# Idle places of TensorE filled in one-core audio kernel, and the product with w_proj put behind the first half of the next tile's scores

## The chip, the core and the metric

The kernel runs on one core of a Trainium2 chip. The metric is device time in microseconds: the median of three runs of the whole kernel. TensorE (PE) multiplies matrices, VectorE (DVE) and ScalarE (ACT) do the elementwise work, GpSimd (POOL) does some of it and issues the indirect DMAs, SyncE (SP) issues the other DMAs. Each engine works through its own list of instructions in order and waits on semaphores for the others.

## The reference

The input x has 64 sequences of 125 frames with 192 channels (C). All arithmetic is float32.

```python
h = sum(softmax(pairs of frames @ w_tok) * pairs of frames)      # 64 x 62 tokens
a = layernorm(h)
q, k, v = split(a @ w_qkv + b_qkv); q = q / 4                    # 12 heads of 16
s = q @ k.T for each head; s = mix heads(s, w_l) + b_l
p = mix heads(softmax(s), w_w) + b_w
h = h + (p @ v) @ w_proj + b_proj
n = layernorm(h)                                                 # 3968 tokens
score = sigmoid(n @ gate_weight.T)                               # 16 experts
each expert takes its 496 best tokens:  out = silu(x Wg.T) * (x Wu.T) @ Wd.T, times the score
shared = silu(n Ws_g.T) * (n Ws_u.T) @ Ws_d.T                    # on all tokens
result = h + scatter_add(expert outputs) + shared
```

## The kernel before

**Stage 1, attention.** Two sequences (124 tokens) make a tile; there are 32 tiles (TILES). A software pipeline runs steps i = -3 to 34, written out by hand for each engine (functions `step`). In step i, TensorE works on tile i (scores in two halves by `mixed_scores`, L1273, then the transposes of the softmax, L1390), on tile i+1 (`hnT` transposes L1321, q and k, v), on tile i+2 (product with w_tok), on tile i-1 (attention times values L1382, its transposes L1398, the product with w_proj) and on tile i-2 (transposes of the second normalised rows L1347, the product with w_gate). Nearly all products go through one helper, so they share line L1264. The product with w_proj needs `oT`, which ScalarE copies out of PSUM (L731) after the transposes L1398; it is the last thing in a step, with the 16-column product with w_gate between the transposes and it. VectorE adds its result to h at the head of its own next step (L896), and the statistics, the greatest scores of both halves (L873), the second normalisation (L846, `row`), the softmax (L881, L927, L933), the scaled keys `ks` (L858), the first stage of tile i+2 (L944 and after), the scaled values (L369) and `hn` (L846) follow in that order. GpSimd computes the other part of `ks` (L534), half of the values (L369) and the powers for both normalisations. The first two steps also copy a row of biases into `ks` on VectorE (L853).

`busy` (L1267) issues matmuls whose result nobody reads, on the identity matrix; three calls stand at the kernel's start and between its first steps.

**Stage 2, shared expert.** All tokens in 8 groups of 496. A group has three pairs of products (gate and up, `shared_in`) and `shared_down`. ScalarE applies Silu (L665), VectorE multiplies (L888). The first group's products are spread over steps 32 and 33, where the attention pipeline empties (`first_shared`). In groups 1 to 4, 13 rounds of a search for each expert's threshold run on VectorE between the products (`try_steps`, L988; `keep_steps`, L1000), each with a small sum over partitions on TensorE (L1488). ROUNDS says how many rounds fall to which group. Groups 5 to 7 carry the making of the index lists.

**Stage 3, experts.** Each of the 16 experts has six blocks (`expert_in`, ten matmuls each). Weights and inputs are split into a high part on ScalarE (`split_high` L765, `split_down` L778, `x_high` L784) and a low part on VectorE (`split_low` L1137 and L1143, `x_low` L1150). The weights of expert e+1 are split while expert e is computed. They come by three DMAs of SP's queue (L427 to L429, `load_in`), 768 and twice 384 KB; ScalarE waits until all three have landed. A block may start when the product of Silu and up (L1202) of the block two before it is done. `expert_down` (L1579, L1581) multiplies with the third matrix, for the last expert after all its six blocks are complete; GpSimd scatters the results in four pieces.

Of the kernel before, what the change touches and what calls it, by code (L numbers as in the profile page):

```python
# [57 lines left out]
ROUNDS = (4, 3, 3, 3)  # L58
# [42 lines left out]
def audio_tower(nc, xT, xp, w_tok, w_qkv, b_qkv, w_l, b_l, w_w, b_w, w_proj, b_proj,  # L101
# [4 lines left out]
    with ExitStack() as ctx:  # L106
# [133 lines left out]
        ps_oT = bank[7][0:HC, 0:KC * SP_].rearrange("p (k n) -> p k n", k=KC)  # L240
# [409 lines left out]
        def _(act):  # L650
# [10 lines left out]
            def shared_silu(n, b):  # L661

                act.wait_ge(sh_g_mm, n + 1)
                count_ge(act, sh_act, n - 1)
                nc.scalar.activation(silu[b][:], ps_g[b][:, 0:GT], ACT.Silu).then_inc(sh_silu, 1)  # L665
# [15 lines left out]
            def step(i, par):  # L681
# [44 lines left out]
                if live(i, -1):  # L726
# [31 lines left out]
            for n in range(FC_SH * FIRST_GROUP, FC_SH * IDS_GROUP):  # L758
                shared_silu(n, n % 2)
# [39 lines left out]
            def expert(e, p, last=False):  # L799
# [4 lines left out]
                if not last:  # L804
# [15 lines left out]
            x_high(0, 0)  # L820

# [4 lines left out]
            expert(0, 0)  # L826
# [8 lines left out]
        def _(dve):  # L835
# [54 lines left out]
            def step(i, par):  # L890
# [16 lines left out]
                if live(i, 1):  # L907
# [4 lines left out]
                                      ALU.add).then_inc(hsum_ready, 1)  # L912
                if live(i, 0):
# [343 lines left out]
        def _(pe):  # L1257
# [396 lines left out]
```

## Time and profile before

| quantity | value |
|---|---|
| time, median of three runs | 881.18 us (880.25 to 882.47) |
| time of the profiled execution | 880.75 us |
| its span, first to last instruction | 878.3 us |
| mean granted TensorE clock | 0.973 of full speed |
| TensorE busy | 839.2 us |
| VectorE, GpSimd, ScalarE busy | 648.2, 472.0, 414.4 us |

Times within the profile count from the first instruction. The attention pipeline takes the stretch up to about 396 us, the shared expert and the routing up to about 523 us, the experts the rest. A granted clock of 1.00 is 2.4 GHz, 0.50 is 1.2 GHz.

### The profile page before, as it was taken

The numbers are of one execution on the slowest core, as the hardware profiler recorded it, in microseconds if no ns is written. First come the engines' busy times: TensorE is split into PE (matmuls) and PEld (weight loads), VectorE is DVE, ScalarE is ACT, GpSimd is POOL, SyncE is SP. The second block draws the span as 40 slices with busy tenths as digits, with TensorE's granted clock in tenths as the row PEclk, the third lists the DMA queues.
The fourth block names the chain that finished last, engine by engine and source line by source line (L and its number), as shares of the span: only waits on it lengthen the run. The fifth ranks groups of instructions, "written<-read, shape, count | busy, mean of one in ns | idle before, by whom it ended". The sixth has DMA issues, their size and how long they took to land.

```text
span 878.3 us, 16054 instructions
## 1 busy us (share of the span) xinstructions
PE 839.2 (96%) x4954; PEld 640.6 (73%) x4954; DVE 648.2 (74%) x1377; ACT 414.4 (47%) x1228; POOL 472.0 (54%) x389
## 2 busy tenths in 40 slices
PE   7899999999999999888999998999999999999993
PEld 3566666666666666555656777898988888888883
DVE  4678888888888888826767537888888787788862
ACT  2456666666666666521111216555555555555530
POOL 3456666666666666600000042576666677677664
PEclk9589999999999999999999999999999999999998
DMA  4521111111111111000010056566665555666532
GB/s 100 133 63 45 49 45 47 47 45 46 48 44 47 45 47 28 11 10 22 19 34 20 18 122 168 125 139 138 139 138 137 135 135 138 148 147 152 97 29 22
DMA packets 70671, 68.59 MB, mean 78 GB/s; under 512 B 34319, under 2 KB 58640, under 8 KB 70609
## 3 DMA queue, kind: packets, MB, share of 16 engines
q1 hardware_dynamic: 29442, 54.82, 22.8%
q0 software_dynamic: 40960, 12.99, 10.7%
q8 instruction: 31, 0.51, 0.2%
q14 instruction: 32, 0.25, 0.1%
q10 hardware_dynamic: 206, 0.01, 0.0%
HBM read 55.08 MB, written 12.44 MB: 77 GB/s over the span
## 4 chain that ended last, share of the span: by engine, by line
PE 85%; issue 6%; DVE 3%; ACT 2%; POOL 2%; DMA 1%; POOLq 0%; DVEq 0%; SPq 0%; ACTq 0%
PE bank L1264 58%; PE bank L1579 8%; PE bank L1382 6%; PE bank L1581 4%; PE bank L1390 2%; PE bank L1533 1%; ACT oT L731 1%; PE bank L1321 1%; PE bank L1270 1%; POOL vs L369 1%; PE bank L1521 1%; PE bank L1398 1%; PE bank L1347 1%; DMA xp_in<-in_xp 1%; DVE ks L858 0%
## 5 line engine op out<-in xcount | busy, mean ns | idle before, releaser
L624 POOL DMA_INDIRECT out_h<-base,idx_s x64 | 142.7, 2230 | 76.7 <-DVE base L1194 47.6
L790 ACT ACTIVATE silu<-bank 128x496 f32<-128x496 f32 x96 | 56.1, 585 | 127.7 <-PE bank L1264 127.0
L1579 PE MATMUL bank<-w_down,act_hi 128*124 128x384 f32 x384 | 109.9, 357 | 2.2 <-DVE act_lo L1209 2.2
L1202 DVE TENSOR_TENSOR act_sh<-silu,bank 128x496 f32<-128x496 f32 x96 | 64.3, 670 | 58.9 <-PE bank L1264 51.0
L1264 PE MATMUL bank<-ks,qT 128*64 128x372 f32 (+3 forms) x512 | 98.2, 504 | 2.9 <-issue 1.8
L1581 PE MATMUL bank<-w_down,act_lo 128*124 128x192 f32 x384 | 96.6, 252 | 0.0
L534 POOL TENSOR_TENSOR ks<-kT,mix_in 64x1488 f32<-64x1488 f32 x32 | 85.3, 2666 | 20.4 <-ACT kT L703 19.8
L605 POOL DMA_INDIRECT xg<-rows_scratch,idx_g x56 | 73.6, 1315 | 29.4 <-issue 27.5
L1264 PE MATMUL bank<-x_hi,w_hi 128*128 128x496 f32 x192 | 75.8, 395 | 3.0 <-DVE act_sh L1202 1.7
L1264 PE MATMUL bank<-x_hi,w_lo 128*128 128x496 f32 x192 | 74.7, 389 | 0.0
L1264 PE MATMUL bank<-x_rem,w_hi 128*128 128x496 f32 x192 | 74.3, 387 | 0.0
L1264 PE MATMUL bank<-x_lo,w_hi 128*128 128x496 f32 x192 | 74.3, 387 | 0.0
L1264 PE MATMUL bank<-x_rem,w_lo 128*128 128x496 f32 x192 | 73.9, 385 | 0.0
L1579 PEld LDWEIGHTS bank<-w_down,act_hi 128*124 128x124 f32 x384 | 70.9, 185 | 3.1 <-DVE act_lo L1209 2.6
L589 POOL DMA_INDIRECT xg<-rows_scratch,idx_all x8 | 10.6, 1325 | 116.1 <-issue 116.1
L1581 PEld LDWEIGHTS bank<-w_down,act_lo 128*124 128x124 f32 x384 | 72.1, 188 | 0.5
L1382 PE MATMUL bank<-vs,probT 128*64 128x192 f32 (+1 forms) x768 | 72.4, 340 | 0.0
L797 ACT CAST act_hi<-act_sh 128x496 fp32r<-128x496 f32 x96 | 57.7, 601 | 28.3 <-DVE act_sh L1202 28.3
L369 POOL TENSOR_TENSOR vs<-v_sb,mix_out 128x1152 f32<-128x1152 f32 x32 | 69.4, 2168 | 0.0
L1209 DVE TENSOR_TENSOR act_lo<-act_sh,act_hi 128x496 fp32r<-128x496 f32 x96 | 64.8, 675 | 4.0 <-ACT act_hi L797 0.9
L1382 PEld LDWEIGHTS bank<-vs,probT 128*64 128x64 f32 (+1 forms) x768 | 52.9, 140 | 15.8 <-issue 7.9
L543 POOL TENSOR_TENSOR rstd<-stats,minus_half 124x1 f32<-124x1 f32 x32 | 17.5, 548 | 83.2 <-DVE stats L842 83.2
(170 smaller groups left out, 1917.9 us busy)
## 6 DMA issues: line engine op xcount, KB each, us to landing
raw_in<-in_w_main SPq DMA_DIRECT2D x16, 768.0 KB, 5.2
raw_in<-in_w_rem SPq DMA_DIRECT2D x32, 384.0 KB, 7.3
raw_down<-in_wd SPq DMA_DIRECT2D x16, 576.0 KB, 5.0
xT_in<-in_xT SPq DMA_DIRECT2D x32, 186.0 KB, 2.4
xp_in<-in_xp SPq DMA_DIRECT2D x32, 186.0 KB
rows_scratch<-row SPq DMA_DIRECT2D x32, 100.8 KB
out_h<-base SPq DMA_DIRECT2D x8, 372.0 KB
out_h<-base,idx_s POOLq DMA_INDIRECT x64, 7.0
```

The costliest lines, as they stand in the source:

```text
L369: return eng.tensor_tensor(vs[p][:, s, 0:PAIRS, :].rearrange("p j (g d) -> p j g d", d=HD), values.rearrange("p (g d) -> p g d", d=HD).uns ...
L534: pool.tensor_tensor(ks[p][0:REM, 1], kT[p][:].unsqueeze(1).to_broadcast([REM, HEADS, TT]), mix_in[0:REM, 1, :].unsqueeze(2).to_broadcast( ...
L605: pool.indirect_dma_start(out=xg[p][:, j, :], out_offset=None, in_=rows_dram, in_offset=bass.IndirectOffsetOnAxis(ap=idx_g[p][:, j:j + 1]. ...
L624: pool.indirect_dma_start(out=out_rows, out_offset=bass.IndirectOffsetOnAxis(ap=idx_s[p][:, j:j + 1].bitcast(U32), axis=0), in_=yo[p][:, j ...
L790: nc.scalar.activation(silu[f % 2][:], ps_g[f % 2][:, 0:CAP], ACT.Silu).then_inc(silu_ready, 1)
L797: nc.scalar.copy(act_hi[p][:, f, :], act_full[f % 2]).then_inc(act_hi_ready, 1)
L1202: dve.tensor_tensor(act_full[f % 2], silu[f % 2][:], ps_u[f % 2][:, 0:CAP], ALU.mult).then_inc(act_ready, 1)
L1209: dve.tensor_tensor(act_lo[p][:, f, :], act_full[f % 2], act_hi[p][:, f, :].bitcast(F32), ALU.subtract).then_inc(act_lo_ready, 1)
L1264: ins = nc.tensor.matmul(out, lhsT, rhs, start=(n == 0), stop=(n == len(pairs) - 1))
L1382: ins = nc.tensor.matmul(ps_o[at, :], probT[p][:, j, at], vs[p][:, s, j, :], start=(j == 0), stop=(j == PAIRS - 1))
L1579: nc.tensor.matmul(ps_y[j % 2][0:SLOTS, 0:2 * C], act_hi[p][:, f, slots], w_down[p][:, f].rearrange("p a c -> p (a c)"), start=(f == 0), s ...
L1581: ins = nc.tensor.matmul(ps_y[j % 2][0:SLOTS, C:2 * C], act_lo[p][:, f, slots], w_down[p][:, f, 0, :], start=False, stop=(f == FC_EXP - 1))
```

## The change

- The product with w_proj for tile i-2 (function `residual`) moves from the end of step i-1 to step i, behind the first half of tile i's scores; in the steps from 32 on it is the first thing of the step. ScalarE's two copies of `oT` become one.
- `busy` works on 256 columns in place of 512, in another bank; it is called with 8, 8 and 4 at the head (before: 4, 4 and 1 of twice the width), after step 0 with 3, and within steps 0 and 1 with 3 behind the first half of the scores.
- The gate product of the first shared chunk moves into step 31 (in the bank of the values), the other chunks of the first group move forward by a place, and the gate product of the second group's first chunk (n = 3) into step 33. ScalarE's Silu and VectorE's multiplications for them move likewise. The first search group gets three rounds in other places and the second group four.
- ScalarE and VectorE split the first two pieces (ScalarE: both halves) of expert 1's weights before expert 0 starts, instead of within it. `x_low` waits for its two inputs one by one.
- The last expert's third product starts when five of six blocks are complete, with the sixth chunk of its first two pieces behind (`last_down`).

```diff
-ROUNDS = (4, 3, 3, 3)
+ROUNDS = (3, 4, 3, 3)
...
+        ps_g_first = [bank[5]] + ps_g
...
@@ ScalarE
-                    for s in range(SEQS):
-                        ins = nc.scalar.copy(oT[p][0:HC, :, s * WIN:(s + 1) * WIN],
-                                             ps_oT[:, :, s * SECOND:s * SECOND + WIN])
-                    ins.then_inc(oT_ready, 1)
+                    nc.scalar.copy(oT[p][0:HC].rearrange("p k (s m) -> p k s m", s=SEQS),
+                                   ps_oT.rearrange("p k (s m) -> p k s m", s=SEQS)[:, :, :, 0:WIN]
+                                   ).then_inc(oT_ready, 1)
...
             for i in range(LEAD, LAST):
+                if i == TILES:
+                    shared_silu(0, 0)
+                if i == TILES + 1:
+                    shared_silu(1, 1)
+                    shared_silu(2, 0)
                 step(i, i % 2)
-                if i >= TILES:
-                    shared_silu(i - TILES, (i - TILES) % 2)
+            shared_silu(FC_SH, 1)
...
-            def expert(e, p, last=False):
+            def expert(e, p, first=False, last=False):
...
-                if not last:
+                if not first and not last:
                     split_high(e + 1, 1 - p, 0)
                     split_high(e + 1, 1 - p, 1)
...
             x_high(0, 0)
+            split_high(1, 1, 0)
+            split_high(1, 1, 1)
...
             split_down(0, 0)
-            expert(0, 0)
+            expert(0, 0, first=True)
@@ VectorE
+                if i >= TILES and i < TILES + 2:
+                    shared_act(i - TILES, i - TILES, 0, i - TILES)
                 if live(i, 0):
                     dve.wait_ge(s_mm, 2 * upto(i, 0))
                     greatest(par, 1)
...
-                if i >= TILES:
-                    shared_act(i - TILES, (i - TILES) % 2, 0, i - TILES)
+            shared_act(2, 0, 0, 2)
...
-                    if k // 2 < ROUNDS[g]:
+                    if g == 0 and k == 0:
+                        try_steps(0)
+                    if g == 0 and k in (2, 4, 6):
+                        keep_steps(k // 2 - 1)
+                    if g == 0 and k in (3, 5):
+                        try_steps(k // 2)
+                    if g > 0 and k // 2 < ROUNDS[g]:
...
             def x_low(e, p):
-                dve.wait_ge(x_hi_ready, 2 * e + 2)
+                dve.wait_ge(x_hi_ready, 2 * e + 1)
...
+                dve.wait_ge(x_hi_ready, 2 * e + 2)
                 dve.tensor_tensor(x_rem[p][REM:2 * REM], ps_x[1][0:REM, 0:CAP], x_rem[p][0:REM].bitcast(F32),
...
             shared_out(7, 1, 1)
+            split_low(1, 1, 0)
+            split_low(1, 1, 1)
             for piece in range(IN_PIECES, IN_PIECES + DOWN_PIECES):
                 split_low(0, 0, piece)
...
-                    if not last:
+                    if not last and not (first and piece < 2):
                         split_low(e + 1, 1 - p, piece)
@@ TensorE
-                    nc.tensor.matmul(bank[3].rearrange("p (a n) -> p a n", a=4), ident[:],
-                                     ident[:].unsqueeze(1).to_broadcast([128, 4, 128]), start=True, stop=True)
+                    nc.tensor.matmul(bank[7][:, 0:256].rearrange("p (a n) -> p a n", a=2), ident[:],
+                                     ident[:].unsqueeze(1).to_broadcast([128, 2, 128]), start=True, stop=True)
...
+            def residual(t, p):
+
+                pe.wait_ge(oT_ready, upto(t, 0))
+                if isinstance(t, int) and t == 0:
+                    pe.wait_ge(proj_loaded, 32)
+                count_ge(pe, res_seq, 3 * upto(t, -1))
+                product(ps_r, [(oT[p][0:HC + 1, 0, :], w_proj_sb[0:HC + 1, 0, :]),
+                               (oT[p][0:HC, 1, :], w_proj_sb[0:HC, 1, :])]).then_inc(r_mm, 1)
+
             def step(i, par):
+                if i >= TILES and live(i, -2):
+                    residual(i - 2, par)
                 if i == TILES:
 
                     pe.wait_ge(prob_ready, TILES)
-                    first_shared(0, True, False)
                     pe.wait_ge(probT_ready, TILES)
                     first_shared(0, False, True)
+                    first_shared(1, True, False)
                 if i == TILES + 1:
                     first_shared(1, False, True)
                     first_shared(2, True, False)
+                    shared_in(1, FC_SH, 1, 0, wsg_sb, ps_g, sh_g_mm)
...
                     mixed_scores(p, 0)
+                if i < TILES and live(i, -2):
+                    residual(i - 2, par)
+                if i == 0 or i == 1:
+                    busy(3)
...
                     mixed_scores(par, 1)
+                if i == TILES - 1:
+
+                    pe.wait_ge(v1_ready, TILES)
+                    pe.wait_ge(vs1_ready, TILES)
+                    pe.wait_ge(ffn_loaded, 64)
+                    first_shared(0, True, False)
...
-                if live(i, -1):
-                    t, p = i - 1, (par + 1) % 2
-                    pe.wait_ge(oT_ready, upto(t, 0))
...
-            busy(4)
+            busy(8)
             pe.wait_ge(tok_loaded, 16)
             for i in range(LEAD, LAST):
                 step(i, i % 2)
                 if i == LEAD + 1:
+                    busy(8)
+                if i == LEAD + 2:
                     busy(4)
-                if i == LEAD + 2:
-                    busy(1)
+                if i == 0:
+                    busy(3)
...
+            def first_search(k):
+                if k in (2, 4, 6):
+                    count_round(k // 2 - 1)
+
+            first_shared(2, False, True)
+            scores()
+            attention_read()
+            shared_group(FIRST_GROUP, first_search, turned=True)
+            for g in range(1, SEARCH_GROUPS):
...
-            expert_down(EXPERTS - 1, 1)
+            pe.wait_ge(down_lo_ready, DOWN_PIECES * EXPERTS)
+            pe.wait_ge(act_lo_ready, FC_EXP * EXPERTS - 1)
+            last_down(0, 0, FC_EXP - 1)
+            last_down(1, 0, 3)
+            pe.wait_ge(act_lo_ready, FC_EXP * EXPERTS)
+            last_down(0, FC_EXP - 1, FC_EXP)
+            last_down(1, 3, FC_EXP)
+            last_down(2, 0, FC_EXP)
+            last_down(3, 0, FC_EXP)
```

## Rows read from the trace of the kernel before

**Rows 1.** The page's first part: busy us, share of the span, instructions of each engine.

```profile
PE 839.2 (96%) x4954; PEld 640.6 (73%) x4954; DVE 648.2 (74%) x1377; ACT 414.4 (47%) x1228; POOL 472.0 (54%) x389
```

**Rows 2.** Stretches: length, busy us of each engine, granted clock, DMA share, GB/s.

```profile
21.00:25.00 4.00, 3.82 (x13) 1.57 (x13) 1.45 (x4) 2.11 (x13) 0.70 (x1) 0.53 0.88 220
...
45.00:49.00 4.00, 4.00 (x26) 2.71 (x27) 1.47 (x6) 0.41 (x2) 3.17 (x4) 0.56 0.65 145
...
372.50:376.50 4.00, 4.00 (x28) 3.00 (x25) 1.71 (x3) 0.59 (x2) 0.00 (x0) 0.57 0.00 0
```

**Rows 3.** Who waited for whom: us in total, times, longest us.

```profile
PEld bank L1264 <- ACT oT L731: 8.7, 31, 0.8
```

**Rows 4.** Timeline of one attention step: start, us, instruction, count, idle before and releaser.

```profile
203.10 0.62 PEld L1264 LDWEIGHTS bank<-w_proj_sb,oT 97*124 97x124 f32 x4 [0.26 <-ACT oT L731]
...
203.94 1.48 PE L1264 MATMUL bank<-ks,qT 128*64 128x372 f32 x8
...
204.76 0.35 DVE L896 TENSOR_TENSOR h_all<-h_all,bank 124x192 f32<-124x192 f32 x1
...
207.24 0.55 DVE L873 TENSOR_REDUCE minus_max<-bank 126x6 f32<-126x372 f32 x1 [0.59 <-PE bank L1264]
...
214.82 1.48 PE L1264 MATMUL bank<-ks,qT 128*64 128x372 f32 x8
...
215.34 0.37 DVE L846 TENSOR_SCALAR hn<-h_all,stats,rstd 124x192 f32<-124x192 f32 x1
```

**Rows 5.** Timeline of the first steps.

```profile
21.18 0.62 PE L1321 MATMUL bank<-ident,hn 124*96 124x124 f32 x2 [1.14 <-DVE hn L846]
...
27.71 2.66 POOL L534 TENSOR_TENSOR ks<-kT,mix_in 64x1488 f32<-64x1488 f32 x1 [2.10 <-ACT kT L703]
...
28.02 3.15 DVE L853 COPY ks<-bl_row 1x1488 f32<-1x1488 f32 x1
...
32.99 2.75 PE L1264 MATMUL bank<-ks,qT 128*64 128x372 f32 x8 [1.83 <-issue]
...
51.20 1.48 PE L1264 MATMUL bank<-ks,qT 128*64 128x372 f32 x8
```

**Rows 6.** Timeline from step 31 to the search's second round.

```profile
366.31 2.78 PE L1264 MATMUL bank<-ks,qT 128*64 128x372 f32 x16
...
371.59 0.42 PE L1347 MATMUL bank<-ident,row 124*96 124x124 f32 x2 [2.50 <-DVE row L846]
...
396.33 3.33 PE L1264 MATMUL bank<-hn2T,wsg_sb 96*128 96x496 f32 x4 [1.70 <-DVE act_sh L888]
...
403.64 0.36 PE L1488 MATMUL bank<-count,onehot_sum 128*128 128x3 f32 x2 [1.59 <-DVE picked L988]
...
407.97 1.91 PE L1264 MATMUL bank<-hn2T,wsg_sb 96*128 96x496 f32 x4
```

**Rows 7.** Timeline around expert 0, with SP's last issue of expert 1's weights.

```profile
515.76 0.60 SPq L429 DMA_DIRECT2D raw_in<-in_w_rem  x1
...
523.94 0.46 PE L1264 MATMUL bank<-x_hi,w_hi 128*128 128x496 f32 x1 [0.68 <-issue]
...
524.46 1.16 ACT L778 CAST w_down<-raw_down 128x1152 fp32r<-128x1152 f32 x1 [2.02 <-DVE base L1014]
...
527.06 0.67 DVE L1202 TENSOR_TENSOR act_sh<-silu,bank 128x496 f32<-128x496 f32 x1
...
530.00 2.86 ACT L765 CAST w_hi<-raw_in 128x1536 fp32r<-128x1536 f32 x2
...
535.72 0.50 PE L1264 MATMUL bank<-x_hi,w_hi 128*128 128x496 f32 x1 [1.73 <-DVE act_sh L1202]
...
541.09 0.47 PE L1264 MATMUL bank<-x_hi,w_hi 128*128 128x496 f32 x1 [0.62 <-issue]
```

**Rows 8.** The tile raw_in between 505 and 540 us: six loads, issue to landing.

```profile
DMA to landing us min/median/max: 5.3/10.2/14.2
```

**Rows 9.** Timeline of the last expert's third product.

```profile
859.22 0.44 PE L1579 MATMUL bank<-w_down,act_hi 128*124 128x384 f32 x1 [2.17 <-DVE act_lo L1209]
```

More of the change, by code:

```diff
@@ L664, in shared_silu @@
                 count_ge(act, sh_act, n - 1)
-                nc.scalar.activation(silu[b][:], ps_g[b][:, 0:GT], ACT.Silu).then_inc(sh_silu, 1)
+                gate = ps_g_first[0] if n == 0 else ps_g[b]
+                nc.scalar.activation(silu[b][:], gate[:, 0:GT], ACT.Silu).then_inc(sh_silu, 1)
             def exponentials_by_head(t, p):
@@ L751, in _ @@
             for i in range(LEAD, LAST):
+                if i == TILES:
[3 more added lines that the diff above has]
+                    shared_silu(2, 0)
                 step(i, i % 2)
-                if i >= TILES:
-                    shared_silu(i - TILES, (i - TILES) % 2)
+            shared_silu(FC_SH, 1)
             act.wait_ge(score_mm, 1)
             nc.scalar.activation(score[:], ps_score, ACT.Copy, bias=0.5, scale=0.5).then_inc(score_done, 1)
-            for n in range(FC_SH * FIRST_GROUP, FC_SH * IDS_GROUP):
+            for n in range(FC_SH * FIRST_GROUP + 1, FC_SH * IDS_GROUP):
                 shared_silu(n, n % 2)
@@ L1397, in step @@
                     for k in range(KC):
-                        ins = nc.tensor.transpose(ps_oT[:, k, :], o_sb[p][:, k * HC:(k + 1) * HC],
+                        ins = nc.tensor.transpose(ps_oT[:, k, 0:SP_], o_sb[p][:, k * HC:(k + 1) * HC],
                                                   ident[0:SP_, 0:SP_])
@@ L1454, in shared_down, with shared_group @@
                 ins.then_inc(sh_y_mm, 1)
-            def shared_group(g, slot):
+            def shared_group(g, slot, turned=False):
                 n, p = FC_SH * g, g % 2
                 b = n % 2
-                shared_in(g, n, b, 0, wsg_sb, ps_g, sh_g_mm)
+                if not turned:
+                    shared_in(g, n, b, 0, wsg_sb, ps_g, sh_g_mm)
                 slot(0)
@@ L1476, in shared_group, with count_round @@
                 slot(7)
-            for g in range(SEARCH_GROUPS):
+            def count_round(n):
+                if n == 0:
+                    pe.wait_ge(const_pool, CONSTS + TABLE_STEPS)
+                pe.wait_ge(counted, 3 * n + 3)
+                nc.tensor.matmul(ps_x[0][:, 8:11], onehot_sum[:], count[:], start=True,
+                                 stop=True).then_inc(count_sum, 1)
+            def first_search(k):
[6 more added lines that the diff above has]
+            for g in range(1, SEARCH_GROUPS):
                 def search(k):
-                    n = sum(ROUNDS[:g]) + k // 2
-                    if g == 0 and k == 0:
-                        scores()
-                        attention_read()
                     if k % 2 == 1 and k // 2 < ROUNDS[g]:
-                        if n == 0:
-                            pe.wait_ge(const_pool, CONSTS + TABLE_STEPS)
-                        pe.wait_ge(counted, 3 * n + 3)
-                        nc.tensor.matmul(ps_x[0][:, 8:11], onehot_sum[:], count[:], start=True,
-                                         stop=True).then_inc(count_sum, 1)
+                        count_round(sum(ROUNDS[:g]) + k // 2)
                 shared_group(FIRST_GROUP + g, search)
@@ L1583, in expert_down, with last_down @@
                     ins.then_inc(y_mm, 1)
+            def last_down(j, first, end):
+                if first == 0:
+                    pe.wait_ge(yo_ready, GROUP * (EXPERTS - 1) + (j - 1))
+                slots = slice(j * SLOTS, (j + 1) * SLOTS)
+                for f in range(first, end):
+                    nc.tensor.matmul(ps_y[j % 2][0:SLOTS, 0:2 * C], act_hi[1][:, f, slots],
+                                     w_down[1][:, f].rearrange("p a c -> p (a c)"), start=(f == 0), stop=False)
+                    ins = nc.tensor.matmul(ps_y[j % 2][0:SLOTS, C:2 * C], act_lo[1][:, f, slots],
+                                           w_down[1][:, f, 0, :], start=False, stop=(f == FC_EXP - 1))
+                if end == FC_EXP:
+                    ins.then_inc(y_mm, 1)
             def expert(e, p, first=False, last=False):
```

13 lines of the change are left out of this document (2 added, 11 removed).

## The prediction

> **What bounds the kernel now.** I read the page first, for the share of each engine: TensorE is busy 839.2 us of the span of 878.3, far ahead of VectorE [rows 1]. So a gain must come from its gaps, or from stretches where it is busy but slow. The stretches show the slow ones: the granted clock is at half from the stretch that begins at 21 us to the one that ends at 49 [rows 2], and from 372.5 to 376.5, behind a gap of 2.5 us, it averages 0.57 [rows 2, 6]. The list of waits then shows the one gap that repeats: 31 times TensorE's weight load for w_proj waits for ScalarE's copy of oT, 8.7 us in all [rows 3]. The timelines give the rest: gaps in the first two steps [rows 5], three between step 31 and the search [rows 6], three around expert 0 [rows 7], one before the last product [rows 9]. The reader should see in each that TensorE waits for a chain over other engines, and ask whether the chain or only the order is the limit.
>
> **The loop.** A step takes 214.82 - 203.94 = 10.88 us [rows 4]. The moved product lasts 203.94 - 203.10 = 0.84 in either place; its wait of 0.26 goes, since oT is ready a half of scores earlier. Some 29 steps gain: 29 x 0.26 = 7.5. What is late next? VectorE's addition (L896), at the head of its step, now waits for a product that follows 1.41 us of scores, and the greatest scores, hence the whole softmax, are queued behind it. I check the new ring. From the start of the product to L896 an estimated 0.96: 0.84, and about 0.1 until a reader starts. From L896 to the point where VectorE can take the second half's greatest: 207.24 - 0.59 - 204.76 = 1.89. From there to the end of hn 215.34 + 0.37 - 207.24 = 8.47, without a gap to squeeze. Then an estimated 0.06 to the transposes, which stand 0.84 behind the product's start. So a step can't be shorter than 0.96 + 1.89 + 8.47 + 0.06 - 0.84 = 10.54. TensorE's own new sum is 10.88 - 0.26 = 10.62. The slack is 0.08: it holds, but barely. I take 0.25 a step, **-7.3** (bounds 0, if VectorE takes all back, and -8.7, all waits of rows 3). The single copy of oT on ScalarE shortens a wait that has gone: nothing, and nothing if its cover is gone either, since it is shorter than the two it replaces.
>
> **The first steps.** Fillers at the head take the time of the old ones (8 of half the width for 4) and stand in a wait for DMA: nothing. Those behind steps -1 and 0 stand in gaps: the clock fell after two gaps, the second of 1.14 us before 21.18 [rows 5]. If they hold it, tile 0's second half of scores and q and k end about 1.4 us sooner. The next limit is a chain that fillers don't shorten: VectorE's bias copy (L853) ended at 28.02 + 3.15 = 31.17, just after GpSimd's product had ended at 27.71 + 2.66 = 30.37 [rows 5]; it had waited for it. With GpSimd some 2 us earlier, tile 1's scores start near 31.0 in place of 32.99. Step 1 took 51.20 - 32.99 = 18.2, all but its end at half clock; at full clock it should take the loop's 10.88 and an estimated 0.8 of waiting on the load behind it, 11.7. Together 2.0 + 6.5 = 8.5. But TensorE still idles before 31.0, by my estimate 2.3 us: it was 1.83 [rows 5], the work ahead of it ends some 2.5 sooner at the full clock, and the scores start 2.0 sooner. That is nearly the 2.5 behind which the clock fell at 372.5, a fall that cost 4.00 x (1 - 0.57) = 1.7 [rows 2]. I count one such fall here and leave 1.0 of it unhidden: **-7.5** (bounds -2.0, clock lost as before; -8.5). Where the clock is low anyway, the three fillers in step 1 last twice as long and could delay the transposes by about 1; that is within the bounds.
>
> **From step 31 to the search.** From step 31's scores to the search's second group chunk it is 407.97 - 366.31 = 41.66 us [rows 6]. The waits of 2.50 and 1.70, and one of 1.59 before the first count, get work moved into them: 5.8. Two falls of the clock, the one at 372.5 and one behind the gap of 1.70, for which I take the same price, cost 1.7 each: 3.4. Given back: the product with w_proj of tile 29 now lies within this stretch (0.84); the normalised rows of tile 29 are ready an estimated 1.6 later against the scores, because their sum waits for that product; and a search round moves to the next group (an estimated 0.3). 5.8 + 3.4 - 0.84 - 1.6 - 0.3 gives **-6.4** (bounds -3.0, both falls stay; -7.5). The Silu with its table load moves ahead of ScalarE's step 32: behind it is the copy of attention's result, which waits for a later product anyway; without that cover it would cost one Silu. The fourth round in group 2 costs what it saves in group 1.
>
> **Expert 0.** The split wait of x_low shortens the wait of 0.68 before 523.94 [rows 7] by about 0.5: VectorE starts one cast earlier. It queues nothing new. But ScalarE now has the two casts of expert 1's weights (2.86) ahead of the cast of w_down, and they wait for all three loads. The last was issued at 515.76, the slowest landing of the six loads is 14.2 [rows 8]: 515.76 + 14.2 = 529.96, just when the casts start in the trace (530.00). ScalarE is free for them from 524.46 - 2.02 = 522.44. So it would sit until 530.0 with w_down's cast, expert 0's first Silu, and through them VectorE's first product of Silu and up behind the wait. Casts to 532.9; from the start of w_down's cast to the end of the first such product 527.06 + 0.67 - 524.46 = 3.27: 536.1. TensorE's third block needs that product; two blocks last (541.09 - 0.62 - 535.72) = 4.75, a little less without the drain, so TensorE stands from 528.0 to 536.1. Four blocks and expert 1's transposes (an estimated 0.9) follow, 10.2 at full clock: 546.3, and 1.7 for a clock that falls in so long a gap: 548.0, in place of 541.09. VectorE's two early splits hide under ScalarE's second cast, and the wait of 1.73 goes. Net **+7.0** (bounds +9.5, a second stretch at half clock, and -0.8, loads early, below).
>
> **The end.** The last product starts after five of six blocks: bounds 0 and -2.17 [rows 9]. Only the order before the first piece changes and four scatters still follow one another: **-0.3**.
>
> **Sum.** -7.3 - 7.5 - 6.4 + 7.0 - 0.3 = -14.5. The profiled execution took 880.75 us, 2.45 more than its span and 0.43 less than the median of 881.18. 880.75 - 14.5 = 866.2; against the median 866.7. I say **866.5**. Changes below 0.3% (2.6 us) can't be told from none here.
>
> **Rivals.** *Weights in time.* The quickest of the six loads landed in 5.3 us [rows 8]; at that, the casts would run at 522.4 to 525.3, the first product would be ready at 528.6, the stall would be about 0.6, and the waits of 1.73 and 0.62 would go: the term is -0.8, the time 858.7. Against it: the gathers and the stores are as before in this stretch, and so the queue that these loads share. The Trainium skill (DMA: Bandwidth & Descriptors, Specifications) puts the limit from HBM for a core at about 358 GB/s; by that figure the 1.57 MB of the three loads take an estimated 4.4 us, ScalarE would not wait, and the sum would be that of this rival. The trace disagrees with it: 14.2 us for one of the loads alone [rows 8]. *Clock lost early.* The gap of 2.3 us and the next let the clock fall for several steps: the early term is -2.0, the time 872. For it speaks the fall at 372.5. *VectorE takes the loop.* The slack of 0.08 is used up by jitter and half or all of the loop's gain goes, the wait only having changed its place: 870 to 874. *Slower.* The same place, worse: L896's wait holds up greatest, exponentials and scaled keys, so that a step grows. It decides when a step exceeds 10.88 + (14.5 - 7.3)/29 = 11.13, that is when the ring is 0.6 longer than I read it; at 11.3 the time would be 880.75 - 7.2 + 29 x 0.42 = 885.7. Against it: every link is a row of the trace.
>
> **Chances.** Forecast 0.56; weights in time 0.20; clock lost early 0.12; loop's gain taken 0.08; slower 0.04. The forecast's own range, from its bounds taken together, is 861 to 872. For 8 in 10 I take in most of the first rival and the next two: 857.5 to 873.5. Faster by over 0.3%: 0.94; within 0.3%: 0.02; slower: 0.04.
>
> **What would show it.** In the changed kernel's profile: steps of 10.6 us and no wait of w_proj's weights for ScalarE in the loop; VectorE's wait before the second greatest near nothing. The third scores near 43 to 45 us and a clock of 1.00 for most of the stretch from 21 to 31. No gap above 1.7 us between step 31 and the search, clock whole. Before the first Silu of expert 0 a wait of ScalarE for raw_in of about 7 us, and a TensorE gap of about 8 with a half clock behind it. The forecast is wrong if that gap is absent, or if steps stay at 10.8.

## The result and the profile after

The changed kernel takes 873.48 us (median of 5 runs, 872.56 to 876.97) against 880.25 before: a ratio over the runs of 0.9942, 95% interval 0.9915 to 0.9969, so 5.1 us less (2.7 to 7.5; the two medians are 6.8 apart). The forecast was 866.5, 14.5 us less. The sign held; the gain is a third to a half of the forecast, and the time lies at the very end of the range. The profiled execution has a span of 871.7 us, 6.6 below the one before, and the mean clock rose from 0.973 to 0.987.

The page's first part, against [rows 1]: TensorE's busy time fell by 6.2 us, nearly all that the span lost, and VectorE's rose by 6.8.

```profile
PE 833.0 (96%) x4994; PEld 641.4 (74%) x4994; DVE 655.0 (75%) x1377; ACT 414.4 (48%) x1196; POOL 472.7 (54%) x389
```

The timeline of one step, against [rows 4] (code lines of this kernel: L903 was L896, L880 was L873, `row` and `hn` L853 were L846, `dT` L554 was L553, `ks` L865 was L858):

```profile
199.91 1.48 PE L1281 MATMUL bank<-ks,qT 128*64 128x372 f32 x8
...
201.31 0.92 PE L1281 MATMUL bank<-w_proj_sb,oT 97*124 97x192 f32 x4
...
202.27 0.35 DVE L903 TENSOR_TENSOR h_all<-h_all,bank 124x192 f32<-124x192 f32 x1 [0.37 <-PE bank L1281]
...
204.08 0.53 DVE L880 TENSOR_REDUCE minus_max<-bank 126x6 f32<-126x372 f32 x1
204.44 0.71 POOL L554 TENSOR_TENSOR dT<-xT_in 96x248 f32<-96x248 f32 x1
204.62 0.66 DVE L853 TENSOR_SCALAR row<-h_all,stats,rstd 124x192 f32<-124x192 f32 x1
...
205.33 0.42 PE L1386 MATMUL bank<-ident,row 124*96 124x124 f32 x2
...
205.77 0.47 ACT L681 ACTIVATE bank<-bank 126x372 f32<-126x372 f32 x1 [0.18 <-DVE bank L888]
...
206.14 0.36 ACT L699 COPY hn2T<-bank 96x248 f32<-96x248 f32 x1
...
206.65 0.89 PE L1281 MATMUL bank<-w_tok_sb,dT 96*124 96x192 f32 x4 [0.25 <-ACT hn2T L699]
```

The wait for `oT` is gone, as forecast. But the next scores start at 210.92: a step takes 210.92 - 199.91 = 11.01 us, longer than the 10.88 before and far from 10.62. `row` takes 0.66 in place of 0.37: it now runs beside GpSimd's `dT`. In the trace before it came just behind it:

```profile
206.93 0.71 POOL L553 TENSOR_TENSOR dT<-xT_in 96x248 f32<-96x248 f32 x1
...
207.70 0.37 DVE L846 TENSOR_SCALAR row<-h_all,stats,rstd 124x192 f32<-124x192 f32 x1
```

And TensorE has a new wait, 0.25 ahead of the product with w_tok. Of TensorE's waits for another engine the list of waits has it as the largest in total; these are three of them:

```profile
PE bank L1281 <- ACT hn2T L699: 6.8, 26, 0.5
PE bank L1281 <- DVE act_sh L1219: 5.4, 1, 5.4
PE bank L1281 <- DVE ks L865: 2.9, 2, 2.6
```

The second is expert 0, in the timeline around it, against [rows 7]:

```profile
499.23 2.90 SPq L428 DMA_DIRECT2D raw_in<-in_w_main  x1
...
503.62 0.85 SPq L430 DMA_DIRECT2D raw_in<-in_w_rem  x1
...
515.76 2.85 ACT L770 CAST w_hi<-raw_in 128x1536 fp32r<-128x1536 f32 x2 [5.14 <-DMA raw_in<-in_w_rem]
...
519.57 1.05 ACT L795 ACTIVATE silu<-bank 128x496 f32<-128x496 f32 x2
...
521.83 0.78 PE L1281 MATMUL bank<-x_hi,w_hi 128*128 128x496 f32 x1 [5.45 <-DVE act_sh L1219]
```

The third is tile 1's scores, against [rows 5]; the fillers in step 1 then run 2.93 us at the low clock, and so push the transposes of `hn`, which was ready at 35.05, to 36.90:

```profile
31.91 2.33 PE L1281 MATMUL bank<-ks,qT 128*64 128x372 f32 x8 [2.59 <-DVE ks L865]
34.17 2.93 PE L1287 MATMUL bank<-ident 128*128 128x256 f32 x6
```

Stretches of the changed kernel, against [rows 2] (granted clock third from the end): the low clock now lasts from 32 to about 40, not from 21 to 49.

```profile
28.00:32.00 4.00, 1.41 (x9) 0.93 (x9) 3.99 (x3) 0.79 (x1) 4.00 (x2) 1.00 0.00 0
32.00:36.00 4.00, 4.00 (x12) 2.11 (x13) 3.14 (x8) 0.00 (x0) 0.64 (x2) 0.55 0.26 61
36.00:40.00 4.00, 4.00 (x15) 1.82 (x14) 0.57 (x2) 2.12 (x13) 1.30 (x2) 0.60 1.01 261
...
365.00:400.00 35.00, 32.37 (x169) 19.91 (x166) 16.69 (x55) 11.08 (x35) 5.44 (x7) 1.00 0.04 13
...
487.00:499.00 12.00, 12.00 (x72) 9.71 (x70) 7.56 (x14) 3.42 (x3) 2.86 (x2) 1.00 0.03 6
...
521.83:527.00 5.17, 5.17 (x13) 4.17 (x14) 4.10 (x6) 1.75 (x3) 4.28 (x3) 0.50 0.54 145
```

And one stretch of the kernel before that the prediction left out, behind the small products for the index lists; in the changed kernel the same products stand in the row from 487 to 499 above, at the full clock:

```profile
499.00:511.00 12.00, 12.00 (x60) 11.27 (x59) 5.17 (x9) 1.38 (x2) 4.46 (x4) 0.72 0.08 19
```

The end of the stretch from step 31 to the search, against [rows 6]: step 31's scores and the gate product of the search's second chunk.

```profile
364.57 1.48 PE L1281 MATMUL bank<-ks,qT 128*64 128x372 f32 x8
...
398.83 1.41 PE L1281 MATMUL bank<-hn2T,wsg_sb 96*128 96x496 f32 x3
```

The whole account, from places that both traces have (change of the distance between them, after less before):

| stretch, before and after | forecast | measured |
|---|---|---|
| to step 2's second half of scores, 52.95 and 48.56 | -7.5 | -4.4 |
| 28 steps, to 357.96 and 356.80 | -7.3 | +3.2 |
| to the gate product of the search's second chunk, 407.97 and 398.83 | -6.4 | -8.0 |
| to expert 0's first block, 523.94 and 511.66 | 0 | -3.1 |
| to the first block behind expert 0's third product, 552.45 and 545.55 | +7.0 | +5.4 |
| to the end, 878.3 and 871.7 | -0.3 | +0.3 |
| sum | -14.5 | -6.6 |

### The profile page after: what moved, and what is told of

It reads as the page before. It is cut to its first block, busy times and chain, and to the rows that moved or that the text cites. A ratio compares the mean times of both kernels' runs of the same rounds, so it can differ in the third digit from the quotient of the medians.

```text
span 871.7 us, 16104 instructions
## 1 busy us (share of the span) xinstructions
PE 833.0 (96%) x4994; PEld 641.4 (74%) x4994; DVE 655.0 (75%) x1377; ACT 414.4 (48%) x1196; POOL 472.7 (54%) x389
## 3 DMA queue, kind: packets, MB, share of 16 engines
q0 software_dynamic: 40960, 12.99, 10.7%
## 4 chain that ended last, share of the span: by engine, by line
PE 77%; DVE 11%; issue 6%; ACT 2%; DMA 1%; POOL 1%; SPq 1%; POOLq 0%; DVEq 0%; ACTq 0%
PE bank L1281 50%; PE bank L1616 8%; PE bank L1417 7%; PE bank L1618 4%; PE bank L1425 3%; DVE row L853 2%; DVE minus_max L880 2%; PE bank L1287 2%; DVE bank L888 2%; PE bank L1570 1%; DMA raw_in<-in_w_rem 1%; ACT hn2T L699 1%; DVE h_all L903 1%; DVE hnT L918 1%; PE bank L1558 1%
## 5 line engine op out<-in xcount | busy, mean ns | idle before, releaser
L1616 PE MATMUL bank<-w_down,act_hi 128*124 128x384 f32 x360 | 102.9, 356 | 0.0
L1281 PE MATMUL bank<-ks,qT 128*64 128x372 f32 (+3 forms) x512 | 96.3, 495 | 2.8 <-DVE ks L865 2.6
L1618 PE MATMUL bank<-w_down,act_lo 128*124 128x192 f32 x360 | 90.3, 251 | 0.0
L1417 PE MATMUL bank<-vs,probT 128*64 128x192 f32 (+1 forms) x768 | 69.4, 330 | 0.0
L1618 PEld LDWEIGHTS bank<-w_down,act_lo 128*124 128x124 f32 x360 | 67.5, 187 | 0.5
L674 ACT ACTIVATE bank<-bank,minus_max 126x62 f32<-126x62 f32 x192 | 55.1, 289 | 26.1 <-DVE minus_max L880 26.1
L1616 PEld LDWEIGHTS bank<-w_down,act_hi 128*124 128x124 f32 x360 | 66.3, 184 | 0.5
```

The costliest lines, as they stand in the source:

```text
L1281: ins = nc.tensor.matmul(out, lhsT, rhs, start=(n == 0), stop=(n == len(pairs) - 1))
L1417: ins = nc.tensor.matmul(ps_o[at, :], probT[p][:, j, at], vs[p][:, s, j, :], start=(j == 0), stop=(j == PAIRS - 1))
L1616: nc.tensor.matmul(ps_y[j % 2][0:SLOTS, 0:2 * C], act_hi[p][:, f, slots], w_down[p][:, f].rearrange("p a c -> p (a c)"), start=(f == 0), s ...
L1618: ins = nc.tensor.matmul(ps_y[j % 2][0:SLOTS, C:2 * C], act_lo[p][:, f, slots], w_down[p][:, f, 0, :], start=False, stop=(f == FC_EXP - 1))
```

## The experiments

Every ratio is to the kernel before, run on the same chip, with its 95% interval. A step's length is the distance between the transposes of `hn` of two tiles.

**The move undone.** In the changed kernel, the product at the end of the step, behind the product with w_gate:

```diff
...
-                if i < TILES and live(i, -2):
-                    residual(i - 2, par)
...
+                if live(i, -1):
+                    residual(i - 1, (par + 1) % 2)
```

> The changed kernel with one part undone: the product with w_proj stands at the end of its step again. Theory (late rows): in the changed kernel a step takes 11.01 us in place of 10.88, because the product, now behind 1.41 us of scores, makes VectorE's second normalisation late, and TensorE waits 0.25 for ScalarE's copy of those rows (hn2T) ahead of the product with w_tok and about 0.12 for the rows themselves. With the product back a step takes 10.88, the 0.26 wait of the weights of w_proj on ScalarE's oT returns, the wait on hn2T is gone: 28 x 0.12 = 3.4 us less than the changed kernel, about 870. Rival (not the move): the step grew by something else of the change (the single copy of oT, the other bank of the fillers); then steps stay at 11.0 and the time at 873.5.

865.86 us, 0.9850 (0.9822 to 0.9879). Steps of 10.81: the move costs 0.20 a step, 5.6 us in 28. The profile is 10.0 us shorter than that of the changed kernel; 5.3 of that lie in the 28 steps, 2.4 between the search and the end of expert 0 (a wait of 4.08 for the gathered rows, but a stall of only 0.87), 1.1 in the first steps and 1.0 between the loop and the search. The steps are also 0.06 shorter than the 10.87 before, in line with the single copy of `oT`: the wait for `oT` is there again for it to shorten, 0.21 in place of 0.26.

```profile
207.11 0.62 PEld L1281 LDWEIGHTS bank<-w_proj_sb,oT 97*124 97x124 f32 x4 [0.21 <-ACT oT L732]
```

**The move alone, in the kernel before** (the same edit, the other way round).

> The kernel before with one part of the change alone: the product with w_proj behind the first half of the next tile's scores. If the move by itself makes the step longer (its result comes 1.5 us later against the second half's scores, and VectorE's chain and the second normalised rows behind it come late), the wait of the weights of w_proj for oT goes and a step is 11.0 us all the same, in place of 10.87: 28 x 0.13 = 3.6 us more than before, about 883.5. By the prediction (VectorE's ring is just short enough): 10.62 a step, about 873.5.

883.13 us, 1.0064 (1.0042 to 1.0086): slower. Steps of 11.02, with 0.25 for `hn2T` and `row` at 0.66:

```profile
197.08 0.66 DVE L846 TENSOR_SCALAR row<-h_all,stats,rstd 124x192 f32<-124x192 f32 x1
...
199.12 0.89 PE L1264 MATMUL bank<-w_tok_sb,dT 96*124 96x192 f32 x4 [0.25 <-ACT hn2T L697]
```

So the step grew by the move, and by nothing else of the change.

**The product with w_tok later**, behind attention times values.

```diff
-                if live(i, 2):
-                    t, p = i + 2, par
-                    pe.wait_ge(dT_ready, upto(t, 0))
...
                     ins.then_inc(o_mm, 1)
+                if live(i, 2):
+                    t, p = i + 2, par
+                    pe.wait_ge(dT_ready, upto(t, 0))
...
```

> The changed kernel with the product with w_proj left where the change puts it, and the product with w_tok moved behind attention times values, so that nothing on TensorE needs the copy hn2T for 2.2 us more. Late rows: the wait of 0.25 for hn2T is gone, the 0.12 for the rows stays: a step of 10.76, 28 x 0.25 = 7 us less, about 866.5. Rival (VectorE's own ring from the product over the softmax to hn sets the step): 11.0 stays, 873 to 874, and a wait of TensorE for hn appears.

873.70 us, 0.9922 (0.9896 to 0.9949); steps of 11.04. The wait for `hn2T` went, but the edit made its own: ScalarE's tanh of this product is late, and VectorE waits for it.

```profile
210.43 0.37 DVE L953 SCALAR_TENSOR_TENSOR bank<-bank,diff 124x192 f32<-124x192 f32 x1 [0.28 <-ACT bank L722]
```

That doesn't tell the two theories apart.

**The product earlier**: `residual(i - 2, par)` between the scores of the two sequences.

```diff
                 for s in range(SEQS):
+                    if s == 1 and between is not None:
+                        between()
```

> The changed kernel with the product with w_proj 0.74 us earlier: behind half of the first half's scores (one sequence of two) in steps 0 to 31. Late rows: VectorE's addition no longer delays its second greatest, the rows are ready some 0.5 us sooner, both waits of TensorE (0.25 and 0.12) are gone, and the wait for oT stays hidden behind 0.7 us of scores: a step of 10.62, 28 x 0.39 = 11 us less, about 862.5. Rival (VectorE is the ring and full): a step shorter by at most what VectorE's own work allows, 10.8 to 10.9, about 870. If the move itself is not the cause, 873.5.

903.70 us, 1.0277 (1.0242 to 1.0311). Every theory missed. The timeline shows why:

```profile
201.03 1.47 PE L1281 MATMUL bank<-ks,qT 128*64 128x372 f32 x4
202.43 0.92 PE L1281 MATMUL bank<-w_proj_sb,oT 97*124 97x192 f32 x4
203.28 1.47 PE L1281 MATMUL bank<-ks,qT 128*62 128x372 f32 x4
```

One sequence's four products take as long as both sequences' eight did (1.48). Together they ran side by side, one on 64 columns and one on 62; parted, the step pays 1.4 us more of TensorE and takes 12.0 to 12.4. The Trainium skill (TensorEngine Tiling (Array Packing), Key Properties) says that different tiles of the array can work in parallel; the trace agrees, 1.48 for eight and 1.47 for four. This run says nothing on VectorE.

**Less VectorE behind the softmax.** The first form of this edit tested whether a tile's number is a plain one, which all are, so it reached no tile: that run, at 0.9914 (0.9887 to 0.9941), repeats the changed kernel. The second form scales the keys of half the heads, so its result is not that of the reference:

```diff
+                n = HEADS if t < 2 else HEADS // 2
-                dve.tensor_tensor(ks[p][:, 0], ...
+                dve.tensor_tensor(ks[p][:, 0, 0:n], ...
```

> As the run of the short keys, whose edit reached no tile (all tile numbers are plain numbers in the written-out loop, so that run is a repeat of the changed kernel): now VectorE scales the keys of 6 of 12 heads for tiles 2 to 31, 0.85 us less of VectorE in a step behind the softmax; the scores of the other heads are not those of the reference. Late rows alone: 11.01 a step stays, 871 to 873. VectorE's ring: TensorE's own 10.6 to 10.7, about 863.

877.57 us, 0.9984 (0.9955 to 1.0014): the scaled keys took 0.92 in place of 1.70, and apart from the first five steps and the last none got shorter than 11.01. VectorE's ring does not set the step. In 13 steps it even took 11.56:

```profile
81.25 0.70 POOL L554 TENSOR_TENSOR dT<-xT_in 96x248 f32<-96x248 f32 x1
81.42 1.20 DVE L853 TENSOR_SCALAR row<-h_all,stats,rstd 124x192 f32<-124x192 f32 x1
81.92 0.58 POOL L560 TENSOR_TENSOR diff<-xp_in 124x192 f32<-124x192 f32 x1
```

There two GpSimd operations follow one another beside `row`, which ends just behind the second. `row` is 0.55 longer than at 0.65, and the step is 0.55 longer (11.56 for 11.01): the chain through `row` sets it.

**The copy first.** Short keys, and ScalarE's `hn2T` ahead of the exponential:

```diff
+                    nc.scalar.copy(hn2T[:, :, bass.ds(t * TT, TT)], ps_hT).then_inc(hn2T_ready, 1)
                 if live(i, 0):
                     exponentials_at_once(i).then_inc(exp_done, 1)
-                    nc.scalar.copy(hn2T[:, :, bass.ds(t * TT, TT)], ps_hT).then_inc(hn2T_ready, 1)
```

> The short keys for tiles 2 to 31 and, beside them, ScalarE's copy hn2T ahead of the exponential of the second half instead of behind it. Late rows: the copy starts when its transposes end, some 0.3 us sooner; TensorE's wait of 0.25 for hn2T goes and the 0.12 for the rows stays, a step of about 10.76; the exponential comes 0.3 later, which the short keys pay for: about 866. VectorE's ring alone: no change against the run with short keys alone.

861.05 us, 0.9788 (0.9752 to 0.9825), steps of 10.65, even shorter than expected: both waits are gone. Yet `row` still ran beside `dT` and took 0.66 in most of the steps:

```profile
197.27 0.71 POOL L554 TENSOR_TENSOR dT<-xT_in 96x248 f32<-96x248 f32 x1
...
197.44 0.66 DVE L853 TENSOR_SCALAR row<-h_all,stats,rstd 124x192 f32<-124x192 f32 x1
...
199.11 0.89 PE L1282 MATMUL bank<-w_tok_sb,dT 96*124 96x192 f32 x4
```

So with the copy ahead of the exponential, and room on VectorE, the longer `row` costs the step next to nothing. The same with all keys scaled:

> The changed kernel, all keys scaled, with ScalarE's copy hn2T ahead of the exponential of the second half. If VectorE's ring has no room (the exponential and the copy of k come 0.3 to 0.4 later, and the short keys no longer pay for it): TensorE's wait for hn2T goes and one for hn takes its place, a step of 11.1 to 11.3, 876 to 881. If the order of the two on ScalarE alone made the step long: 10.65 as with short keys, about 863.5.

874.84 us, 0.9965 (0.9942 to 0.9989), steps of 11.08, and TensorE waits for `hn`:

```profile
203.40 0.42 PE L1354 MATMUL bank<-ident,hn 124*96 124x124 f32 x2 [0.23 <-DVE hn L853]
```

So VectorE's ring had next to no room either: paid for with its time, the copy gains nothing. By an estimate, 11.08 less the 0.36 that the copy puts ahead of the exponential, that ring takes some 10.7.

**The overlap taken away.** GpSimd's `dT` waits for `row`:

```diff
+                    if live(i, -2):
+                        pool.wait_ge(hn2_ready, upto(i - 2, 0))
...
                     pool.wait_ge(xT_loaded[p], loaded_of(t, p))
```

> The changed kernel with one wait more: GpSimd's difference of the tokens (dT) waits for VectorE's row, so that the two no longer run beside each other. Theory (the port that VectorE and GpSimd share): row takes 0.37 in place of 0.66, so its transposes start on time and the copy hn2T ends 0.3 sooner; both waits of TensorE (0.12 and 0.25) go, a step of 10.65, 28 x 0.36 = 10 us less than the changed kernel, about 863.5. Rival 1 (row's length is no matter, the order of the chain is): 11.0, 873.5. Rival 2: dT now comes late for the product with w_tok and the wait only changes its name, 10.9 to 11.0.

865.14 us, 0.9841 (0.9814 to 0.9869), steps of 10.74:

```profile
208.75 0.38 DVE L856 TENSOR_SCALAR row<-h_all,stats,rstd 124x192 f32<-124x192 f32 x1
...
209.50 0.71 POOL L557 TENSOR_TENSOR dT<-xT_in 96x248 f32<-96x248 f32 x1 [0.89 <-DVE row L856]
...
210.48 0.62 PEld L1284 LDWEIGHTS bank<-w_tok_sb,dT 96*124 96x124 f32 x4 [0.39 <-POOL dT L557]
210.51 0.89 PE L1284 MATMUL bank<-w_tok_sb,dT 96*124 96x192 f32 x4
```

`row` is back at 0.38, and the wait of the product for `hn2T` is under what the trace marks. One wait on another engine gives back 0.27 of the 0.39 that the step lacked. A little of the second rival is there too: the weights of w_tok now wait for the late `dT`. Not all of the time is the step: the profile is 8.6 us shorter than that of the changed kernel, 6.0 of them in the 28 steps and 4.2 in the first steps, where the clock held, while it fell once more ahead of the experts (1.7 lost).

**Another way to hide the copy of `oT`.** The product at the end of its step, the transposes of `o_sb` two places earlier:

```diff
                     for j in range(PAIRS):
+                        if j == 4 and live(i, -1):
+                            o_transposes()
```

> The product with w_proj back at the end of its step (as in the run that undid the move), and the two transposes of o_sb moved two places forward among the six transposes of the softmax, so that ScalarE's copy of oT runs beside 0.7 us of TensorE's work in place of 0.44. The wait of the weights of w_proj, 0.19 us a step in that run, goes without a later result for VectorE: steps of 10.62 in place of 10.81, 29 x 0.19 = 5.5 us less than 865.9, about 860.4. Rival: o_sb is not ready two places earlier, and the wait only moves to its transposes: 10.8 a step, 866.

862.23 us, 0.9819 (0.9790 to 0.9848), steps of 10.64, and no wait for `oT`: the step that the change was to bring, with nothing later for VectorE.

**Fillers in the gap ahead of tile 1's scores**: `busy(8)` in place of `busy(3)` behind step 0.

> The changed kernel with 8 in place of 3 fillers behind step 0, 2.4 us more work on the identity matrix in TensorE's gap of 2.59 us ahead of tile 1's scores. Theory: the half clock from about 32 to 39 us stands behind that gap; with the gap filled the clock is whole, step 1 starts its second half at 35.2 in place of 37.45 and tile 2's scores start at 43.0 in place of 45.66: 2.6 us less, about 870.9. Rival: the clock falls there for another reason, or the fillers only push tile 1's scores back: the third scores start at 45.5 or later, 873.5.

871.61 us, 0.9930 (0.9904 to 0.9955). The clock is 1.00 from 20 to 50, and tile 2's scores start at 41.35. But in other runs the clock held there with no more than three fillers: behind gaps of 2.29 (the run above) and 2.18 (the next), while it fell behind 2.59 in the changed kernel, behind 2.07 in the run with the move undone and behind 1.71 in the run with the product earlier. The gap's length alone doesn't decide it, so the gain of the fillers is not shown.

**The early split undone.** The move is kept; ScalarE and VectorE split expert 1's first pieces within expert 0 again.

> The changed kernel with one part undone: the first two pieces of expert 1's weights are split within expert 0 again, on ScalarE and VectorE. Theory: ScalarE's wait of 5.1 us for raw_in ahead of w_down's cast and of expert 0's first Silu makes TensorE stall 5.45 us at expert 0's third block, and the clock falls behind the stall; by the start of the next expert's blocks this costs 5.7 us against the kernel before. With it undone the wait moves behind the first two Silus, the stall is back at 1.7 and 0.6: about 867.8. Rival: the landing of the weights holds expert 0 in either order; then a stall of 4 us or more stays, and the time is 872 or more.

868.07 us, 0.9876 (0.9849 to 0.9904), as expected; the stalls are 1.71 and 0.36. Some 2.6 us of the gain in the profiled execution (865.61) is a clock that held in step 1 (32.36 from the first transposes of `hn` to the fourth, 34.93 in the changed kernel).

**The loads earlier**, the early split kept:

```diff
-            for g in range(IDS_GROUP):
+            for g in range(IDS_GROUP - 1):
                 store_base(g, g % 2)
...
             next_in(1)
+            store_base(IDS_GROUP - 1, (IDS_GROUP - 1) % 2)
```

> The changed kernel with the loads of expert 1's weights issued ahead of the store of group 6 on SP's queue, about 2.4 us sooner (raw_in is free when VectorE's last split of expert 0's weights ends). If the landing of these loads sets the stall in expert 0: ScalarE's wait and TensorE's stall of 5.45 us shrink by up to 2.4, about 871. Rival: the loads share the DMA engines with the gathers of the experts' rows and land no sooner, or the gathers land later and TensorE waits for those: 873.5.

866.97 us, 0.9853 (0.9820 to 0.9886), more than expected.

```profile
497.17 0.57 SPq L428 DMA_DIRECT2D raw_in<-in_w_main  x1
497.79 0.61 SPq L429 DMA_DIRECT2D raw_in<-in_w_rem  x1
498.45 0.59 SPq L430 DMA_DIRECT2D raw_in<-in_w_rem  x1
...
518.18 0.50 PE L1282 MATMUL bank<-x_hi,w_hi 128*128 128x496 f32 x1 [0.22 <-DVE act_sh L1220]
```

The three issues take 1.9 us in place of 5.2, and each load lands within 11.0 us in place of 12.1: all are there by 498.45 + 11.0 = 509.5 in place of 515.7, ahead of ScalarE. The stall of 5.45 is 0.22; TensorE waits 1.86 for the gathered rows instead, in place of 0.56. From expert 0's first block to the first behind its third product it is 26.15 us, against 33.89 in the changed kernel and 28.51 before.

**Together.** Product at the end with the earlier transposes, early split undone with the third Silu ahead of its second half, bias rows of both tiles copied first:

> What the runs point to, together: the product with w_proj at the end of its step with the transposes of o_sb two places forward (862.2 in its run), the early split of expert 1's weights undone, with the third Silu and product of expert 0 ahead of the second half of that split, and both bias rows of the scaled keys copied before tile 0 instead of one before each of tiles 0 and 1. Theory: steps of 10.64; TensorE's stalls in expert 0 add to about 1 us in place of 2.96; tile 1's scores start when VectorE and GpSimd have their keys, 2 us sooner, with no gap for the clock to fall behind: 862.2 - 2 - 2 = about 858. Rivals: the gathers of expert 0's rows hold TensorE instead, 860; the third Silu was not the limit, 860.

858.36 us, 0.9750 (0.9719 to 0.9780). The time is the expected one, but its profile, of the slowest of the six runs (862.34), doesn't bear out the terms: the gap ahead of tile 1's scores is gone, but step 3 then waits 1.44 for `hn` and the clock falls there, so the early steps gain nothing; and around expert 0 TensorE still waits 2.86 for the gathered rows, 1.36 at a block and 2.23 ahead of the third product. The change kept, with `dT` behind `row` and the earlier loads:

> The changed kernel with two edits: dT waits for row, and the loads of expert 1's weights ahead of the store of group 6. If both hold and add: 10.65 a step and no stall in expert 0, 873.5 - 10 - 6.5 = about 857. If the loads' gain hung on the place in time (the gathers now late): 860 to 862.

860.07 us, 0.9781 (0.9759 to 0.9803): not the full sum, and in the rival's range. In its profile the stall is gone, but the 28 steps give 7.2 us (10.74 a step), not 10, and TensorE waits 2.42 for the gathered rows in place of 0.56. The product at the end, with the earlier transposes and the earlier loads:

> The product with w_proj at the end of its step with the transposes of o_sb two places forward (862.2 in its run), and the loads of expert 1's weights ahead of the store of group 6: the stall of 2.96 in expert 0 goes, the wait of 3.45 for the gathered rows stays: about 859. Rival: the earlier loads push the gathers later by as much, 862.

857.88 us, 0.9766 (0.9743 to 0.9788). No stall is left in expert 0, and the wait for the gathered rows is 0.58, not 3.45. All three beat both kernels; their intervals overlap.

## Why the prediction was right or wrong

**The loop: wrong, and the step that failed.** The prediction said "The slack is 0.08: it holds, but barely", and took 0.25 a step off; measured, a step grew by 0.13, and the term is +3.2 in place of -7.3. Two things failed. It followed VectorE's ring to `hn` alone, and not the second chain that the late product feeds: addition, `row`, then its transposes on the one side and ScalarE's exponential on the other, the copy `hn2T` behind both, and the product with w_tok. That chain was read nowhere, so its price was missing. And it summed VectorE's operations at the durations of the trace before, in which `row` (0.37) ran beside no GpSimd operation. Moved, it met one and took 0.66: `dT` stands in GpSimd's list right behind the power that `row` waits for, so the late sum made both late, `dT` by 1.54 (4.53 behind the step's scores for 2.99) and `row` by 0.95 (4.71 for 3.76). The chain came out at 11.02 (0.96 to the addition, 2.35 to `row`, 0.66, 0.05, 1.32 to the product with w_tok, 5.68 to the next product with w_proj). That these add up to a step is so by the way they are read; that this chain sets the step is shown by the runs that lengthen `row`, part it from `dT` or (with short keys) take the exponential out of it: 11.56, 10.74 and 10.65. The ring to `hn` itself was read about right: the changed kernel has next to no wait for `hn` in the loop. The bound of 0 at the bad end was wrong: it allowed VectorE to take the gain back, but not a step longer than before. The rival that ends slower had the right place and the wrong link; the move by itself is slower, though by 0.13 a step, where that rival needs over 0.25 for the whole kernel to be slower. The rival in which VectorE takes the loop gives 870 to 874, where the time lies, but that is luck: the loop lost 3.2 and not nothing, and other terms made up for it.

**The port.** `row` takes 0.37 alone, 0.66 beside one GpSimd operation and 1.20 beside two. The Trainium skill (SBUF — State Buffer, Who interferes with whom) says that VectorE and GpSimd share one pair of ports, that a tensor_scalar of VectorE between SBUF tiles can use it, and that then one engine holds the pair for its whole instruction while the other is fully blocked. The trace agrees: `row` ends 0.13 and 0.12 us behind the GpSimd operations beside it, and with the overlap taken away it takes 0.38. VectorE's copy of the bias row is a second case: 0.93 us at 14.56, with no GpSimd operation beside it, and 2.96 at 27.13, beside one of 2.67 that started at 26.62.

**The first steps: right in mechanism, off in size.** Tile 1's scores came 1.1 sooner, not 2.0: GpSimd's product started at 26.62 in place of 27.71, and so VectorE's bias copy, which waits it out, ended at 30.09, 1.1 sooner only. One fall of the clock was counted at 1.7, with 1.0 unhidden; the rows above give 4 x (1 - 0.55) + 4 x (1 - 0.60) = 3.4, and the sum shows nothing that hid it. The fillers pushed the transposes by 1.85, not by about 1. Of the rival with the clock lost early about half came true.

**Step 31 to the search: right.** Read as in the prediction, from step 31's scores, the stretch went from 41.66 to 398.83 - 364.57 = 34.26: -7.4, 1.0 better than forecast (the -8.0 of the account holds the last step of the loop too). The clock stayed whole (1.00 from 365 to 400), and waits of 1.27, 0.25, 0.42 and 0.45 are left. Which term gave the 1.0 was not traced.

**Expert 0: right**, mechanism and order. ScalarE waits 5.1 (forecast about 7), the stall is 5.45 (8.1), the clock falls behind it (0.50 from 521.83 to 527), the term is +5.4 (+7.0); it was smaller because the loads landed in 12.1 at most, not 14.2. The rival with weights in time was a matter of SP's queue: one store moved brings it about.

**A stretch left out**, -3.1 ahead of the experts. The clock that had fallen behind the index products stayed whole here, though these products did not change. In the 12 us around the cast of these lists it fell again in the profiles of six of the experiments (0.74 to 0.86), and it held in the run of the move alone in the kernel before (1.00). So no part of the change is shown to cause this gain; it may be chance.

**The end**: +0.3 for -0.3, nothing either way.

## What to carry to other kernels

When a product is moved later, follow every reader of its result to where each rejoins the engine that bounds, and not only the longest-looking ring; the slack of each is what the move may cost. Durations of VectorE operations between SBUF tiles hold only for the neighbours they had: check what GpSimd does at the new place. Ahead of a wait that a change puts early on an engine, look at the queue that feeds it: one store moved behind three loads turned a term of +5.4 us into a gain.

## What the runs showed that was not expected

- Two products, on 64 and 62 columns, run side by side at no extra time (eight instructions in 1.48, four in 1.47); putting another product between them costs 1.4 us.
- VectorE's operation beside GpSimd's waits out two of them in a row: 1.20 us for 0.37.
- Three loads on SP's queue go out in 1.9 us behind GpSimd's first gather, and in 5.2 behind the third. Why was not tested.
- The clock fell behind a gap of 1.71 us in one kernel (the product earlier) and held behind 2.33 in another (the last one above), at the same place ahead of tile 1's scores: what else decides is open.
